# Moving the last block's dense experts behind the last routed tile, and opening and closing the level loop differently

**Profile.** The page is one execution under the profiler, slowest core; times in us unless marked ns, Lnnn a source line. Parts: engine busy times, 40 slices in busy tenths (PEclk is TensorE's granted clock), DMA queues, the critical chain, the costliest instruction groups (busy, mean ns, idle before and its releaser), DMA issues. The chain is left out here.

```text
span 819.4 us, 11540 instructions
## 1 busy us (share of the span) xinstructions
PE 723.5 (88%) x3481; PEld 424.3 (52%) x3481; DVE 561.4 (69%) x1620; ACT 509.9 (62%) x774; POOL 180.5 (22%) x216
## 2 busy tenths in 40 slices
PE   2848999999999999999994799759999999879992
PEld 1643444444444444444442699535555656568871
DVE  7775667877787887778787547854666554654546
ACT  1736888888888888888883787841323443424330
POOL 2240000000000000000000434200445456646570
PEclk9977999999999999999997799879999999979997
DMA  5206999999998888878780300031002122134008
GB/s 135 78 0 193 300 287 256 291 244 304 266 263 233 239 246 236 258 220 253 230 252 4 140 1 2 0 108 23 27 31 71 57 70 74 43 81 105 23 27 283
DMA packets 97934, 121.92 MB, mean 149 GB/s; under 512 B 8510, under 2 KB 76355, under 8 KB 97616
## 3 DMA queue, kind: packets, MB, share of 16 engines
q1 hardware_dynamic: 93840, 113.72, 48.4%
q0 software_dynamic: 4032, 7.47, 2.8%
HBM read 87.47 MB, written 34.60 MB: 149 GB/s over the span
## 5 line engine op out<-in xcount | busy, mean ns | idle before, releaser
L565 DVE SCALAR_TENSOR_TENSOR probs<-adj,probs 128x1024 f32<-128x1024 int32 x128 | 156.8, 1225 | 82.9 <-ACT probs L538 74.9
L488 PE MATMUL ps<-x,qT 128*128 128x512 f16 x768 | 189.2, 384 | 3.4 <-PEq L210 3.4
L538 ACT ACTIVATE probs<-ps 128x1024 f32<-128x1024 f32 x128 | 131.1, 1024 | 52.2 <-PE ps L488 52.2
L549 ACT ACTIVATE mask<-probs 128x1024 fp8e4<-128x1024 f32 x128 | 134.0, 1047 | 0.0
L500 PE MATMUL ps<-probs,v 128*128 128x512 f32 x256 | 130.7, 592 | 0.0
L1461 PE MATMUL ps<-mask,parts 128*128 128x512 fp8e4 x512 | 119.7, 385 | 8.4 <-DVE parts L1828 8.4
L488 PEld LDWEIGHTS ps<-x,qT 128*128 128x128 f16 x768 | 75.8, 99 | 95.8 <-issue 7.4
L571 DVE TENSOR_TENSOR p_lo<-probs,p_hi 128x512 f16<-128x512 f32 x128 | 87.6, 685 | 0.1
L785 POOL MEMSET hT<- 128x128 f32 x1 | 0.2, 204 | 379.1 <-POOLq L441 379.1
L1461 PEld LDWEIGHTS ps<-mask,parts 128*128 128x128 f16 x512 | 50.2, 100 | 61.4 <-DVE parts L1828 8.5
L1788 POOL DMA_INDIRECT mixed_spill<-mask x70 | 68.9, 985 | 53.9 <-issue 28.2
(11 more groups left out here) (308 smaller groups left out, 1011.7 us busy)
## 6 DMA issues: line engine op xcount, KB each, us to landing
adj<-in_adj SPq DMA_DIRECT2D x128, 512.0 KB, 4.6
sorted_rows_spill<-blank SPq DMA_DIRECT2D x32, 528.0 KB, 7.0
sorted_rows_spill<-blank SPq DMA_DIRECT2D x14, 330.0 KB, 8.4
mask<-sorted_rows_spill SPq DMA_DIRECT2D x35, 132.0 KB, 2.3
mask<-mixed_spill SPq DMA_DIRECT2D x7, 512.0 KB, 7.7
mask<-in_x SPq DMA_DIRECT2D x4, 512.0 KB, 6.4
feat_spill<-mask SPq DMA_DIRECT2D x8, 256.0 KB, 2.0
x_feat<-in_x SPq DMA_DIRECT2D x8, 256.0 KB, 4.4
```

What stands on the lines that cost most here:

```text
L488: ins = nc.tensor.matmul(out, qT[:, q_half, j], kT[:, c, k_half * GROUP:(k_half + 1) * GROUP], start=(n == 0), stop=(n == 2))
L538: nc.scalar.activation(probs[:, k % RING, :], ps[:, b:b + 2, :].rearrange("p b n -> p (b n)"), ACT.Exp, scale=1.0 / QK_SCALE ** 2).then_in ...
L549: nc.scalar.activation(mask[:, k * W:(k + 1) * W], probs[:, k % RING, :], ACT.Sign, saturate=False).then_inc(mask_kept, 1)
L565: nc.vector.scalar_tensor_tensor(out=probs[:, k % RING, :], in0=adj[:, k % LOADS, :], scalar=0.0, in1=probs[:, k % RING, :], op0=ALU.is_gt ...
```

**Old kernel.**

- time, median of 3 runs: 819.14 us (818.82 to 819.97)
- time of the profiled execution: 821.12 us
- its span: 819.4 us
- PE busy: 723.5 us (88%)
- DVE busy: 561.4 us (69%)
- ACT busy: 509.9 us (62%)
- POOL busy: 180.5 us (22%)
- mean granted TensorE clock: 0.951 of full speed
- one dense expert's up / down on PE, in the chain: 1.72 us / 1.78 us
- scatters of outputs from 776 us on, mean of one: 1.005 us
- chunk gathering, 128x512 fp8 matmul, mean: 0.385 us

**Computes.**

```python
# second graph layer
e = (tanh(xn @ W + b) @ a)[:, 0]
w = where(mask, exp(e[None, :] - max), 0)
x = x + (w / sum(w)) @ (xn @ W)
# second mixture: each row takes the plain sum of its 2 best of 8 experts
xn = layernorm(x)
gate_scores = xn @ Wg + bg
_, idx = top_k(gate_scores, 2)
mask = one_hot(idx, 8).sum(-2)
h = gelu(einsum('td,edh->teh', xn, W1) + b1)     # 128 -> 256
y = einsum('teh,ehd->ted', h, W2) + b2           # 256 -> 128
x = x + einsum('ted,te->td', y, mask)
```

**Change tried.** Four things. The first weights are made in the mixing stage, and the values are made in pieces of 1, 1, 2, then 4 tiles instead of 4 throughout. Inside the level loop POOL sends the outputs of only the first 9 tiles (`SENT`), and sends those of tiles 9 to 12 after it; SyncE clears the loop's semaphores by runs of numbers instead of one by one. The statistics, the gates and the choice of the last block are taken in pieces, later, between routed tiles. The dense experts start later and are spread wider: 3 ups and 3 downs ahead of the last routed tile's own work instead of 5 ups and 4 downs; the rest comes behind it.

```diff
+SENT = 9
@@ mix_and_project, DVE
-                ec.mark(nc.vector.memset(sb["lift"][:, :], 0.0))
+                ec.mark(nc.vector.memset(sb["lift"][:, :], LEVEL))
...
-                ec.mark(nc.vector.tensor_scalar(e, e, ends_all[:, 0:1], None, ALU.subtract))
+                nc.vector.tensor_scalar(e, e, ends_all[:, 0:1], None, ALU.subtract).then_inc(e_ready, 1)
...
+                dve.wait_ge(weight_ready, 1)
+                ec.mark(nc.vector.scalar_tensor_tensor(out=sb["weight"][:, :], in0=sb["weight"][:, :], scalar=SUM_SCALE * PART_SCALE, in1=valid,
+                                                       op0=ALU.mult, op1=ALU.mult))
@@ mix_and_project, ACT
+                act.wait_ge(e_ready, 1)
+                nc.scalar.activation(sb["weight"][:, :], e, ACT.Exp).then_inc(weight_ready, 1)
+def number_runs(handles):
+
+    numbers = sorted(handle.num for handle in handles)
+    starts = [n for n in numbers if n - 1 not in numbers]
+    return [range(n, next(m for m in itertools.count(n) if m not in numbers)) for n in starts]
@@ gather_and_route
+        PIECES = [(0, 1), (1, 2), (2, 4)] + [(t, t + SUB) for t in range(SUB, TILES, SUB)]
-        CHOOSE_AT, STAGE_AT, DENSE_AT = FIRST, FIRST, FIRST + 3
-        DENSE_UP = {FIRST + 5 + 2 * e: e for e in range(E // 2 + 1)}
-        DENSE_DOWN = {FIRST + 7 + 2 * e: e for e in range(E // 2)}
+        MEASURE_AT, STAGE_AT, GATE_AFTER, CHOOSE_AT, DENSE_AT = FIRST, FIRST + 3, FIRST + 3, FIRST + 4, FIRST + 5
+        DENSE_UP = {FIRST + 9 + 4 * e: e for e in range(4)}
+        DENSE_DOWN = {FIRST + 11 + 4 * e: e for e in range(3)}
+        ADDS_BEFORE = {0: 2, 2: 1, 4: 1}
@@ SP
-                    for spent in each_level:
+                    for spent in number_runs(each_level):
                         sp.sem_clear(spent)
@@ PE, gather_chunk
-                        if c == 0 and h % 2 == 0:
-                            pe.wait_ge(parts_ready, h // 2 + 1)
+                            if c == 0 and t in first_tiles:
+                                pe.wait_ge(parts_ready, first_tiles.index(t) + 1)
@@ PE, after the level loop
-                pe.wait_ge(last_added, 1)
-                turn(LAST).then_inc(last_turned, 1)
                 up(FIRST)
-                pe.wait_ge(last_xT, 1)
-                gate().then_inc(last_gates, 1)
...
                     down(k)
+                    if k == STAGE_AT - 1:
+                        pe.wait_ge(last_added, 1)
+                        turn(LAST).then_inc(last_turned, 1)
+                    if k == GATE_AFTER:
+                        pe.wait_ge(last_xT, 1)
+                        gate().then_inc(last_gates, 1)
@@ ACT, level loop
-                    nc.scalar.activation(spare[:, :], sb["ident"][:, 0:1], ACT.Exp)
                     act.wait_ge(level_open, level)
                     act.sem_inc(entered, 1)
+                    for i in range(len(PIECES)):
+                        keep_high(i)
                     act.wait_ge(exponent_ready, 1)
+                    act.wait_ge(values_ready, len(PIECES))
                     nc.scalar.activation(weight[:, :], exponent[:, :], ACT.Exp).then_inc(exp_ready, 1)
-                    for g in range(GROUPS):
-                        keep_high(g)
@@ POOL
                     dispatch(level, LAST - 2)
-                    for k in range(5, 9):
+                    for k in range(5, SENT):
                         results(k)
                     dispatch(level, LAST - 1)
-                    for k in range(9, FIRST):
-                        results(k)
+                    pool.wait_ge(y_ready[0], FIRST)
...
-                for k in range(FIRST, ROUTED_STEPS):
+                for k in range(SENT, ROUTED_STEPS):
                     results(k)
@@ DVE, level loop: the values are made ahead of the exponent of the next level
+                    make_values(0)
+                    for i in range(1, len(PIECES)):
+                        make_values(i)
+                        keep_low(i - 1)
+                        dve.wait_ge(parts_ready, i)
+                    keep_low(len(PIECES) - 1)
@@ DVE, after the level loop
-                measure(LAST, last, last_measured)
...
+                    if k == MEASURE_AT:
+                        gather_statistics(LAST, last)
+                    if k == MEASURE_AT + 1:
+                        find_variance(LAST, last)
+                    if k == MEASURE_AT + 2:
+                        find_root(LAST, last, last_measured)
                     if k == CHOOSE_AT:
                         dve.wait_ge(last_gates, 1)
                         dve.wait_ge(last_measured, 1)
-                        choose(LAST, last)
+                        find_places(LAST, last)
+                    if k == CHOOSE_AT + 1:
+                        mark_places(LAST, last)
                         dve.sem_inc(last_chosen, 1)
...
-                while len(left_) > 2:
-                    dense_add(left_.pop(0))
                 for g in range(LAST):
-                    if left_ and g:
+                    for _ in range(ADDS_BEFORE.get(g, 0)):
                         dense_add(left_.pop(0))
...
+                for e_ in left_:
+                    dense_add(e_)
```

More of the change, by code:

```diff
@@ L1 @@
+import itertools
 import math
@@ L751, in mix_and_project @@
         end_chain = sem("end_chain")
+        e_ready, weight_ready = sem("e_ready"), sem("weight_ready")
         def rows_kept(eng, g):
@@ L1231, in gather_and_route @@
         sumsT = buf("sumsT3", [P, GROUP])
-        exponent, weight = buf("exponent", [P, TILES]), buf("weight", [P, TILES])
-        spare = buf("spare", [P, 1])
+        exponent, weight = buf("exponent", [P, TILES]), sb["weight"]
         take, inverse = (buf(n, [P, SUB])[:, :] for n in ("take", "inverse"))
@@ L1324, in gather_and_route @@
         rows_in = [[make(f"rows_in{u}_{name}") for u in range(LOADS)] for make, name in ((level_sem, "early"), (sem, "rest"))]
[L1326 to L1333, removed]
+        of_tiles = ("tile_turned", "tokens_ready", "current_ready", "up_ready", "gelu_ready", "down_ready", "y_ready")
+        early, late = [level_sem(f"{name}_first") for name in of_tiles], [sem(f"{name}_rest") for name in of_tiles]
+        tile_turned, tokens_ready, current_ready, up_ready, gelu_ready, down_ready, y_ready = zip(early, late)
         y_out = [[sem(f"y_out{u}_{name}") for u in range(n)] for n, name in zip(OUTS, ("first", "rest"))]
@@ L1417, in level_of @@
                     for u in range(OUTS[0]):
-                        sp.wait_ge(y_out[0][u], level * (32 * len(range(u, FIRST, OUTS[0]))))
+                        sp.wait_ge(y_out[0][u], level * (32 * len(range(u, SENT, OUTS[0]))))
                         sp.sem_inc(entered, 1)
@@ L1431, in _ @@
                 for u in range(OUTS[1]):
-                    sp.wait_ge(y_out[1][u], 32 * len(range(u, ROUTED_STEPS - FIRST, OUTS[1])))
+                    sp.wait_ge(y_out[1][u], 32 * len(range(u, ROUTED_STEPS - SENT, OUTS[1])))
                 for g in range(LAST):
@@ L1446, in _ @@
             def _(pe):
+                first_tiles = [first_ for first_, _ in PIECES]
                 def gather_chunk(c, between):
                     for h in range(2 * GROUPS):
-                        if c == 0 and h % 2 == 0:
-                            pe.wait_ge(parts_ready, h // 2 + 1)
                         if h == 0 and c >= 2:
@@ L1631, in _, with keep_high @@
             def _(act):
-                def keep_high(g):
-                    act.wait_ge(values_ready, g + 1)
-                    nc.scalar.activation(parts[:, g * SUB:(g + 1) * SUB, 0, :], values[:, g % VALUE_SLOTS, :, :], ACT.Copy,
+                def keep_high(i):
+                    first_, end_ = PIECES[i]
+                    act.wait_ge(values_ready, i + 1)
+                    nc.scalar.activation(parts[:, first_:end_, 0, :], values[:, i % VALUE_SLOTS, 0:end_ - first_, :], ACT.Copy,
                                          scale=1.0 / PART_SCALE).then_inc(hi_ready, 1)
@@ L1725, in _ @@
                 levels(act, level_of)
-                act.wait_ge(last_turned, 1)
-                keep_turned().then_inc(last_xT, 1)
                 def dense_gelus(e_):
@@ L1743, in _ @@
                     if k == STAGE_AT:
+                        act.wait_ge(last_turned, 1)
+                        keep_turned().then_inc(last_xT, 1)
                         act.wait_ge(last_measured, 1)
@@ L1785, in results @@
                 def results(k):
-                    pool.wait_ge(y_ready[rest(k)], nth(k) + 1)
+                    if k < SENT or k >= FIRST:
+                        pool.wait_ge(y_ready[rest(k)], nth(k) + 1)
+                    out = y_out[0][k % OUTS[0]] if k < SENT else y_out[1][(k - SENT) % OUTS[1]]
                     for h in range(2):
@@ L1790, in results @@
                             out_offset=bass.IndirectOffsetOnAxis(ap=sorted_rows[:, k, h, D:D + 1].bitcast(U32), axis=0),
```

(32 more changed lines are left out.)

**Outcome.** New time over old: 0.9855, so faster.

The kernel after takes 808.17 us (807.91 to 808.45, 4 runs) against 819.21 us (818.82 to 819.97) before: a ratio of 0.9855, with a 95% interval of 0.9841 to 0.9869. Timed again later, beside other kernels, it came to 0.9863 (0.9845 to 0.988).

The account below looks back on a forecast made before the run. The prediction ran the chain through PE's start, the loop-end wait, POOL's scatters and DVE's tail: 819.1 - 11.3 (DVE's end, 804.4 against 815.7) - 2.6 (start) is about 805.5 us, between 801.5 and 810.5.

Parts of the forecast that it names:

- The start: Start of the level loop: with weights ready and one-tile pieces, PE starts about 2.6 us sooner than 549.2 us, gain kept.
- The stall at the loop's end: End of the level loop: tile 17's load starts near 719 us, and PE's 5.6 us wait for it goes almost wholly.
- The slow-clocked matmuls behind the stall: PE just after its wait for tile 17: the slow-clocked matmuls give back perhaps 2 us more.
- The last tile: Tail: two ups and one down leave the stretch ahead, 5.2 us; altogether the last tile is done 13 us sooner, near 778.5.
- POOL's queue: Behind the loop: 52 scatters in a row from 712.6 us, 66 us, ending at 779 at the soonest, expected 781.5.
- What is given back on DVE: DVE's tail: from 789 us, the second dense add done, it needs 15.4 us, to 804.4 against 815.7 before.
- The last store: End of the kernel, after DVE's end: the last store's 3.7 us stay.
- The rival, a loop end held by another engine: Loop's end: SyncE leaves no sooner, stall stays, late dense adds lengthen DVE's tail 5.5 us: about 822 us; slower given 0.03.

**Why the prediction was right.**

The forecast was 805.5 us with a range of 801.5 to 810.5; the measured 808.17 us lies in it, and the gain of 11.0 us is four fifths of the 13.6 forecast. (The terms of the sum, 819.1 - 11.3 - 2.6, make 805.2; it was written as about 805.5.)

The main cause of the gain is the end of the level loop. SyncE left the loop only when eight scatters of outputs (those of four tiles) had landed, which POOL had no need to send within it, and PE stood still for 5.6 us until SyncE could load the next tile, number 17: that is the stall. With the sends behind the loop the stall is gone. Put into the kernel before by itself, the new loop end took 6.1 us off; taken back from the kernel after by itself, it cost 5.9 us. The new start took 2.5 us off by itself, and the new tail (fewer dense experts ahead of the last routed tile, statistics and gates in pieces) is worth 4.0 us, but only once the stall is gone. Singly these make 12.6 us. The measured 11.0 is less because start and end together take 7.1 us off and not 8.6; why they overlap wasn't looked into.

Step by step, where moments of the two profiles are compared with both laid over one another at the first gathering matmul:

- The start, forecast to be 2.6 us sooner, with the gain kept: right, at 2.5 us with the start alone. Its make-up was off. By the profiles 1.85 us of it is the shorter way to the first matmul, because ACT's 1.28 us table load still stands in it, now ahead of a copy instead of an exponential. Another 0.83 us is the half-clock stretch, which ends sooner.
- The stall at the loop's end, forecast to go almost wholly, with tile 17's rows ordered near 719 us: right, and they were ordered at 712.6 us, or 715.3 laid over. The single clears of semaphores that were also replaced cost nothing: with them back the kernel took 808.12 us.
- The slow-clocked matmuls behind the stall, forecast to give back "perhaps 2 us more": not shown as such. The same four matmuls do take 1.71 us at 1.2 GHz and 0.87 us at 2.4. But with the new loop end put alone into the kernel before, the last tile came only 6.1 us sooner, 0.5 more than the stall. With the stall put back into the kernel after, a wait of 2.4 us went along with a last tile 5.8 us later, 3.4 more than the wait. So the price depends on what PE has to do next, and part of the slow clock in that run came ahead of the wait.
- The last tile, forecast 13 us sooner, start left out (5.2 us of it for two ups and one down moved behind): 11.8 us, at 779.6 us instead of 778.5. The moved work itself is right: 5.65 us between the two places of the dense experts in the kernel after.
- POOL's queue, forecast as 52 scatters in a row, 66 us, expected to end at 781.5: nearly right. From first to last it took 68.5 us and ended at 783.1. Beyond its pace POOL stood idle in it for only 1.3 us, all after 766 us, so at the end POOL and PE were level: by an estimate from these rows, the queue without these waits would have ended 1.3 us sooner, and the last tile's own two scatters, straight behind its outputs, 1.2 us sooner. The queue also began 2 us later than forecast, because POOL now waits for the outputs of tile 12 before it leaves the loop. None of this set the time by much: with the same dense experts packed closer together, further ahead of the last tile, the last scatter ended 3.7 us later still, and the kernel took 808.61 us, level with the kernel after by its ratio to the kernel before (0.9849 against 0.9855).
- What is given back on DVE, forecast at 804.4 us for its end: 805.7. The second dense add, forecast done at 789, was done at 791.1, and DVE turned to the first pair 3.5 us after it was there. The rest of its tail then took 14.6 us instead of 15.4.
- The last store was forecast to stay at 3.7 us after DVE; it took 2.8. In the kernel before a pair's addition ends DVE's work, and SyncE has two stores left to issue, of which the second, of a block that was ready long before, waits for its turn behind the first. In the kernel after the last dense add ends it, and one store is left.

That the profiled spans fell by 13.6 us, just as forecast, is partly luck. DVE's end came 1.3 us later than forecast, the last store gave back 0.9 us that nobody had counted on, and another 0.87 us had been won ahead of the changed part, by no doing of the change. The medians fell by 11.0 us only. The sum was taken from one profiled execution of the kernel before, at 821.12 us, which is 1.9 us over the median of its runs. That fits most of the difference, but which microseconds were peculiar to that execution isn't shown.

The rival, a loop end held by another engine, would have left the kernel at 822 us. None held it: SyncE ordered tile 17's rows 1.8 us after the outputs of the loop's last tile were ready, at 710.8 us.

**What to carry to other kernels.**

When a loop's end is a barrier, look at what it waits for: sends that nothing inside the loop needs belong behind it, and here that was half of the gain. The parts of a change needn't add up: the later dense experts, with statistics and gates in pieces, brought nothing while PE stalled and 4.0 us once it didn't, so a part that measures as useless alone should be tried again with the others in place. In a tail where one engine does two kinds of work in a fixed order, fill its waits with whichever is ready: another order of the adds, one line of the kernel, gave another 1 to 3 us, while sharing the work with a second engine cost more than it saved.

**What the runs showed of the hardware.**

- At half clock a tile's four `up` matmuls take 1.71 us instead of 0.87. In each of the four profiles in which PE waited for tile 17's rows (2.4 to 5.6 us) the clock was at half when PE went on. Of the ten without that wait, seven kept the full clock from 700 to 745 us and three fell to half for a while. One of the three, in which PE did the same matmuls as in a run that kept the full clock, came to its last tile 3.0 us later with it. So such a fall isn't tied to the stall alone, and a sum that is taken from one profile can be off by that much.
- VectorE is slowed where it and GpSimd both add from SBUF, and GpSimd hardly is: four VectorE additions of 128x128 took 4.47 us instead of 1.14 beside GpSimd's 128x512 sums, six of seven of which took 1.26 to 1.33 us, while a VectorE addition with one input in PSUM kept its 0.68 us.
- A table load of 1.28 us stands ahead of the first ACT instruction of the loop even if that is a plain copy. The Trainium skill says, in "ScalarE: Activation LUTs", section "Table sets: the hidden batching unit", that copy is in every set, which would make one expect no load for it; the trace shows the load all the same, at 544.53 us, 2.1 us after an exponential had ended. The next one comes only ahead of the first gelu, at 632.98 us.
- The last store costs 2.8 us from the last VectorE instruction to the end of the span where it is the only one still to be issued, and 3.7 us where SyncE has another to issue ahead of it: the two are issued 0.42 us apart (815.74 and 816.16 us in the kernel before), and the second lands 2.8 us after its issue instead of 2.3.
